# A decoder layer on one core: the opening in 27 slots, head-pair folds beside the first self-attention

## The chip, the cores and the metric

One core of a Trainium2 chip runs the whole layer for eight batches in one program. The metric is the device time of one execution in microseconds (us). The core's engines run side by side and meet only at semaphores: TensorE (PE in the profile), VectorE (DVE), ScalarE (ACT), GpSimd (POOL) and SyncE (SP), which issues the DMAs.

## The reference

```python
x = x + self_attention(layernorm(x), wq, wk, wv, wo)      # 16 heads of 16, causal, 256 tokens
x = x + cross_attention(layernorm(x), ctx, Wq, w_kc_q, w_kc_kv, W_qr, W_kr, Wo)
        # 16 heads; q through four matrices, keys and values from one latent ctx (1601 x 64), rotated
x = x + ffn(layernorm(x), w_gate, w_up, w_down)           # weights rounded to -1, 0, 1 times a scale
```

x is (8, 256, 256) and ctx (8, 1601, 64), all float32. The matrices around the latent do not depend on x, so the kernel multiplies them out once ("folds") into two small matrices for each pair of heads.

## The kernel before

A batch takes four quarters (four heads each) of 13 steps, one step for each 128 keys. Beside a quarter's scores and contexts TensorE computes the *chunks* of the next one, 32 matmuls of 402 keys whose row maxima VectorE takes, and pieces of the next batch's self-attention and of the last batch's feed-forward. The end of the last batch is written out apart; it stands so in the kernel before and after, and the diff leaves it alone.

This case is about what comes before the first score of batch 0, where no earlier batch gives cover. Every engine runs its own program in the order in which the code is written, so a wait holds all that follows on that engine. The opening has these parts:

- Transposes of wq, wk, wv and wo (L1607, L1615).
- Eight folds, one for each pair of heads (`fold(hp, stage)`): stage 0 transposes W_kr and Wo (L1654, L1657), stage 1 makes the first product (L1663, L1664), stage 2 the second (L1670, L1671), stage 3 the two results M and N (L1678, L1681). ScalarE copies the result of each stage out of PSUM. The inputs lie in two sets of buffers, filled by 13 DMAs a pair (L472 to L478).
- Feed-forward weights, three matrices: sum of magnitudes (L1233), scale (L1621 on TensorE, L1237, L1239), rounding (L1245 to L1249), all on VectorE, then 16 transposes and four ScalarE copies (L1644).
- Self-attention of batch 0 in 12 groups n: scores `s{n}` (L1368, L1369), maxima `m{n}` (L1059), exponentials `e{n}` (L769), reciprocals `r{n}` (L1068), GpSimd's scaling `n{n}` (L621), transposes `t{n}` (L1377), and four products with v, `pv{g}` (L1386, L1387). The output projection `op` is L1437, the second layer norm's transposes `x2T` L1446, the key transposes `k0` to `k3` L1455.
- Query projection (L1517), 32 chunks (L1528) with their maxima (L1159), the maxima turned into a row (L1535, DMA L445), first score (L1545).

The order is a table of slots. TensorE and ScalarE walk through 34 slots; slot s runs stage s mod 4 of fold s // 4, then a feed-forward piece, then the names that `FIRST_PE` or `FIRST_ACT` give for it. Self-attention starts in slot 14, and `s{n}` stands in slot 16 + n. The query projection and the chunks follow when all slots are done. VectorE prepares all three feed-forward matrices first, then does its part of self-attention; GpSimd rotates the latent (`rope`), then scales.

Of the kernel before, what the change touches and what calls it, by code (L numbers as in the profile page):

```python
# [23 lines left out]
F32 = mybir.dt.float32  # L24
# [116 lines left out]
A_FIRST_PE = ["x1T", "kq", "v"]  # L141
for _n in range(GROUPS):
    A_FIRST_PE.append(f"s{_n}")
    if _n >= 4 and _n % 3 == 1:
        A_FIRST_PE.append(f"pv{_n // 3 - 1}")
    if _n >= 1:
        A_FIRST_PE.append(f"t{_n - 1}")
A_FIRST_PE += ["t11", "pv3", "op", "x2T", "k0", "k1", "k2", "k3"]
A_FIRST_DVE = ["lna", "m0"]
for _n in range(1, GROUPS):  # L150
    A_FIRST_DVE += [f"r{_n - 1}", f"m{_n}"]
A_FIRST_DVE += ["r11", "op", "k0", "k1", "k2", "k3"]
A_FIRST_POOL = ["lna", "mask", *(f"n{_n}" for _n in range(GROUPS)), "lnb"]
# [22 lines left out]
A_FIRST = 12  # L176
SLOTS = A_FIRST + 22
FIRST_PE = plan(x1T=14, kq=15, v=15, **{f"s{n}": 16 + n for n in range(GROUPS)})
for _n in range(GROUPS):
# [1643 lines left out]
```

## Time and profile before

| | |
|---|---|
| median of 3 runs | 1683.32 us (1681.89 to 1685.53) |
| the profiled execution | 1685.9 us, of which the span is 1684.2 |
| first score of batch 0 | 176.67 us after the span's start |
| busy over the span | PE 1597.0 us (95%), DVE 971.6, ACT 886.3, POOL 1093.3 |

A row of the timeline gives start, busy time, engine, line and tile; "x4" merges four like instructions. The engine's name with q is its instruction queue, PEld the weight loads. PEclk is the granted clock of TensorE as a share of 2.4 GHz. All times are us from the start of the span.

### The profile page before, as it was taken

The page shows a single profiled execution, that of the slowest core. Times are in us where ns is not written, and L with a number is a line of the kernel's source. Part 1 is how long each engine was busy: PE and PEld are TensorE (multiplying, and loading weights), DVE is VectorE, ACT ScalarE, POOL GpSimd, SP SyncE. Part 2 cuts the span into 40 slices and gives each one's busy share as a digit, 9 for nine tenths or more (in the row PEclk, how much of TensorE's full clock was granted, in tenths as well). Part 3 has the DMA queues.
Part 4 walks back from the last instruction along what each step waited for, and adds up shares of the span by engine and source line. Part 5 has one row for each costly group of instructions (what it writes and reads, how often), then busy time and mean ns, then how long its engine had stood idle before and what let it go on. Part 6 is the DMA issues. An engine that isn't in the chain of part 4 may idle for free.

```text
span 1684.2 us, 23878 instructions
## 1 busy us (share of the span) xinstructions
PE 1597.0 (95%) x7919; PEld 978.0 (58%) x7934; DVE 971.6 (58%) x1861; ACT 886.3 (53%) x1998; POOL 1093.3 (65%) x1000
## 2 busy tenths in 40 slices
PE   5888999999999999999999999999999999999996
PEld 3554556656665656566665656656665666556543
DVE  5214565655567565666567465665557565675645
ACT  2552456554655456555555456555556455554463
POOL 3120586668766786568766786568767686676772
PEclk9897899999999999999999999999999999999998
DMA  7320000000000000000000000000000000000000
GB/s 176 92 61 1 0 8 1 24 7 8 7 23 14 7 7 9 16 14 7 7 23 7 14 8 1 23 14 7 7 23 7 14 7 1 7 14 7 14 7 13
DMA packets 59029, 29.88 MB, mean 18 GB/s; under 512 B 39324, under 2 KB 54684, under 8 KB 58908
## 3 DMA queue, kind: packets, MB, share of 16 engines
q1 hardware_dynamic: 58908, 28.36, 6.3%
q8 instruction: 65, 1.06, 0.3%
q14 instruction: 56, 0.46, 0.1%
HBM read 25.86 MB, written 2.22 MB: 17 GB/s over the span
## 4 chain that ended last, share of the span: by engine, by line
PE 73%; issue 13%; ACT 6%; POOL 4%; DVE 2%; DMA 1%; SPq 0%; ACTq 0%; POOLq 0%
PE p_pv L1555 19%; PE p_mx L1528 10%; PE p_sc L1545 10%; PE p_sc L1546 8%; PE p_side L1368 6%; PE p_side L1469 3%; PE p_mx L1517 3%; ACT ps L769 2%; POOL acc L652 2%; PE p_side L1377 2%; PE p_side L1406 2%; PE p_side L1437 1%; ACT probs L905 1%; PE p_mx L1564 1%; PE p_side L1386 1%
## 5 line engine op out<-in xcount | busy, mean ns | idle before, releaser
L1159 DVE TENSOR_REDUCE pmax<-p_mx 128x1 f32<-128x402 f32 x1024 | 546.7, 571 | 316.8 <-PE p_mx L1528 305.0
L652 POOL TENSOR_TENSOR acc<-acc,probs 128x512 f32<-128x512 f32 x512 | 639.8, 1278 | 91.3 <-ACT probs L905 90.1
L905 ACT ACTIVATE probs<-p_sc 128x512 f32<-128x512 f32 (+1 forms) x832 | 468.9, 597 | 408.3 <-PE p_sc L1546 407.3
L1555 PE MATMUL p_pv<-probs,kv 128*64 128x512 f32 (+1 forms) x1664 | 406.4, 606 | 0.0
L1545 PE MATMUL p_sc<-Q,K 128*128 128x512 f32 (+1 forms) x832 | 372.0, 447 | 3.6 <-ACT probs L905 2.4
L1528 PE MATMUL p_mx<-K,Q 128*128 128x402 f32 x1024 | 334.5, 371 | 6.1 <-ACT sums L745 2.4
L1546 PE MATMUL p_sc<-Q,K 128*128 128x512 f32 (+1 forms) x832 | 328.8, 395 | 0.0
L1528 PEld LDWEIGHTS p_mx<-K,Q 128*128 128x128 f32 x1024 | 182.1, 190 | 173.5 <-issue 117.3
L621 POOL TENSOR_TENSOR ps<-ps,s_inv 128x512 f32<-128x512 f32 x96 | 119.7, 1247 | 133.6 <-DVE s_inv L1068 133.1
L1555 PEld LDWEIGHTS p_pv<-probs,kv 128*64 128x64 f32 (+1 forms) x1664 | 99.6, 136 | 182.8 <-issue 130.9
L1545 PEld LDWEIGHTS p_sc<-Q,K 128*128 128x128 f32 (+1 forms) x832 | 153.8, 185 | 74.2 <-ACT probs L905 23.1
L1546 PEld LDWEIGHTS p_sc<-Q,K 128*128 128x128 f32 (+1 forms) x832 | 154.5, 186 | 9.4
L1179 DVE TENSOR_TENSOR acc<-acc,probs 128x1024 f32<-128x1024 f32 (+1 forms) x95 | 135.8, 1430 | 27.5 <-ACT probs L905 14.3
L1368 PE MATMUL p_side<-kTs,qm 128*128 128x256 f32 (+1 forms) x512 | 121.9, 353 | 29.4 <-ACT ps L769 27.7
L1059 DVE TENSOR_REDUCE s_nm<-p_side 128x2 f32<-128x512 f32 (+1 forms) x96 | 66.4, 692 | 115.9 <-PE p_side L1369 115.6
L1368 PEld LDWEIGHTS p_side<-kTs,qm 128*128 128x128 f32 x512 | 78.6, 190 | 57.0 <-ACT ps L769 38.2
L769 ACT ACTIVATE ps<-p_side,s_nm 128x128 f32<-128x128 f32 (+1 forms) x256 | 103.9, 419 | 2.0 <-DVE s_nm L1059 1.8
L649 POOL TENSOR_TENSOR acc<-probs 128x512 f32<-128x512 f32 x64 | 80.3, 1275 | 25.4 <-ACT probs L905 25.4
L627 POOL CAST Q<-Q 64x1024 fp32r<-64x1024 f32 x32 | 33.0, 1030 | 97.7 <-ACT Q L745 97.7
L745 ACT ACTIVATE pT<-p_side 128x512 f32<-128x512 f32 (+2 forms) x105 | 62.7, 597 | 52.5 <-PE p_side L1377 50.3
L1151 DVE TENSOR_TENSOR Q<-p_mx,Q 64x512 fp32r<-64x512 f32 x64 | 44.1, 690 | 62.8 <-ACT Q L745 62.3
L574 POOL TENSOR_SCALAR ln_vea<-ln_mva 128x2 f32<-128x2 f32 x8 | 1.9, 231 | 105.5 <-DVE ln_mva L1043 105.5
(270 smaller groups left out, 1699.3 us busy)
## 6 DMA issues: line engine op xcount, KB each, us to landing
sums<-r_dram SPq DMA_DIRECT2D x62, 128.0 KB, 2.9
kv_in<-in_ctx_dram SPq DMA_DIRECT2D x8, 384.0 KB
x_in<-in_x_dram SPq DMA_DIRECT2D x8, 256.0 KB, 3.4
out_dram<-xn SPq DMA_DIRECT2D x7, 256.0 KB, 2.2
qm<-in_L_ffn_w_gate_dram SPq DMA_DIRECT2D x2, 512.0 KB, 4.6
probs<-in_L_xattn_Wq_dram SPq DMA_DIRECT2D x8, 128.0 KB, 2.2
probs<-in_L_xattn_Wo_dram SPq DMA_DIRECT2D x8, 128.0 KB, 2.4
ctxT<-in_L_xattn_Wq_dram SPq DMA_DIRECT2D x8, 128.0 KB, 2.2
```

What stands on the lines that cost most here:

```text
L621: pool.tensor_tensor(v, v, s_inv[:, n, 0:nh].unsqueeze(2).to_broadcast([P, nh, w]), ALU.mult).then_inc(s_norm, 1)
L649: pool.tensor_tensor(a[:, cs], probs[:, slot(b, q, 0), cs], probs[:, slot(b, q, 1), cs], ALU.add).then_inc(add_pool[s], 1)
L652: pool.tensor_tensor(a[:, cs], a[:, cs], probs[:, slot(b, q, t), cs], ALU.add).then_inc(add_pool[s], 1)
L769: ins = act.activation(ps[n % 2][:, j * w:(j + 1) * w], a_bank(f"s{n}")[:, j * w:(j + 1) * w], ACT.Exp, bias=s_nm[:, n, j:j + 1], accum_ou ...
L905: act.activation(probs[0:m, slot(b, q, t), s * QC:(s + 1) * QC], p_sc[0:m, s, :], ACT.Exp).then_inc(p_ready[s], 1)
L1159: dve.tensor_reduce(pmax[q % 2][:, c // 4, c % 4:c % 4 + 1], m_bank("mx", b, q, c)[:, 0:CH], AX.X, ALU.max).then_inc(m_out[M_BANK["mx", b, ...
L1179: dve.tensor_tensor(a[0:m, :], a[0:m, :], probs[0:m, slot(b, q, t), :], ALU.add).then_inc(add_dve, 1)
L1368: pe.matmul(o[:, j * w:(j + 1) * w], qm[:, h, qt * P:(qt + 1) * P], kTs[:, h // 8, 0:w], start=True, stop=False)
L1528: pe.matmul(m_bank("mx", b, q, c)[:, 0:CH], Q1[q % 2][:, r * P:(r + 1) * P], K1[bp][:, CH_AT[k]:CH_AT[k] + CH], start=True, stop=True).the ...
L1545: pe.matmul(p_sc[0:m, s, :], K1[bp][:, ks], Q1[q % 2][:, cs], start=True, stop=False)
L1546: pe.matmul(p_sc[0:m, s, :], K2[bp][:, ks], Q2[q % 2][:, cs], start=False, stop=True).then_inc(sc_full[s], 1)
L1555: ins = pe.matmul(p_pv[s * DC:(s + 1) * DC, :], kv[bp][0:m, t, 0:DC], probs[0:m, slot(b, q, t), s * QC:(s + 1) * QC], start=t == 0, stop=t ...
```

## The change

The opening gets 27 slots, and self-attention begins in slot 1. A slot now runs its names first, then the folds, then a feed-forward piece. Fold hp has stage 1 in slot 3 hp + 1, stages 0 and 2 in slot 3 hp + 3 and stage 3 in slot 3 hp + 5, so that a slot holds one stage, or stages 0 and 2 together. `s{n}` stands in slot 4 + n and `t{n}` two slots behind it, ahead of the next scores. `k0` to `k3` move up between the last groups. The query projection is in slot 21 and the chunks, seven a slot, in slots 22 to 26, with the last two folds between them. Stage 1's results are copied by VectorE for the first six folds. The rounding of the feed-forward weights moves from VectorE to GpSimd and is spread, like the rotation, between the groups. Folds have three sets of input buffers; batch 0's x is loaded first; batch 1's x and latent wait for the last fold, since x's buffer now holds stage 1's results.

```diff
+FIRST_PE = {1: ["x1T"], 2: ["kq"], 3: ["v"]}
+for _n in range(GROUPS + 2):
...
+    if _n >= 2:
+        FIRST_PE[4 + _n].append(f"t{_n - 2}")
+        FIRST_ACT[4 + _n].append(f"t{_n - 2}")
+    if _n < GROUPS:
+        FIRST_PE[4 + _n].append(f"s{_n}")
+        FIRST_ACT[4 + _n] += [f"e{_n}"] if _n else []
+        FIRST_DVE[4 + _n] += ([f"r{_n - 1}"] if _n else []) + ([f"m{_n}"] if _n else [])
...
+FIRST_PE |= {18: ["pv3", "k2"], 19: ["op", "k3"], 20: ["x2T"]}
+FIRST_ACT |= {18: ["pv3", "k2"], 19: ["x2", "k3"], 20: ["x2T"]}
+SLOTS = 27
+FOLD_SETS = 3
...
+    for _after, _stages in ((1, (1,)), (3, (0, 2)), (5, (3,))):
...
+FOLD_DVE = 6
+FIRST_QUERIES = 21
+FIRST_CHUNKS = {22 + n: range(7 * n, min(7 * n + 7, NPC)) for n in range(5)}
+FF_TOT_AT = {6: 0, 11: 1, 16: 2}
+FF_T_AT = {8: 0, 13: 1, 18: 2}
...
@@ -500,17 +516,19 @@
+            load_x(0, 0)
             for name, w in (("wq", wq), ("wk", wk), ("wv", wv)):
...
+            fold_loads(2)
             for m in range(1, 3):
+                fold_loads(m + 2)
                 ff_loads(m)
-                fold_loads(m + 1)
-            for hp in range(4, NH // 2):
+            for hp in range(5, NH // 2):
                 fold_loads(hp)
+            sp.wait_ge(fold_mn, NH // 2)
             load_x(1, 1)
...
+            def ff_quantise(m, c):
+                k = 4 * m + 2 * c
+                pool.wait_ge(ffw_chain, 4 * m + 5)
...
+                pool.tensor_scalar(ff_w[c][:, :], ff_w[c][:, :], f_s[:, 9 + m:10 + m], MAGIC, ALU.mult, ALU.add).then_inc(ffw_sc, 1)
+                pool.wait_ge(ffw_sc, k + 1)
+                pool.tensor_scalar(ff_w[c][:, :], ff_w[c][:, :], MAGIC + 1.0, MAGIC - 1.0, ALU.min, ALU.max).then_inc(ffw_sc, 1)
+                pool.wait_ge(ffw_sc, k + 2)
+                pool.tensor_scalar(ff_q[c], ff_w[c][:, :], -MAGIC, 1.0, ALU.add, ALU.mult).then_inc(ffw_q, 1)
...
             for s in range(SLOTS):
-                if s < FOLD_STAGES * (NH // 2):
-                    fold(*divmod(s, FOLD_STAGES))
+                for name in FIRST_PE.get(s, ()):
+                    a_side(0, 0, name)
+                if s == FIRST_QUERIES:
+                    pe.wait_ge(fold_mne, 2)
+                    pe.wait_ge(ffw_te, 12)
+                    query_proj(0, 0, 0)
+                if s in FIRST_CHUNKS:
+                    pe.wait_ge(rows_set, 1)
+                    pe.wait_ge(fold_a2e, 14)
+                    for c in FIRST_CHUNKS[s]:
+                        chunk(0, 0, 0, c)
+                for hp, stage in FOLD_AT.get(s, ()):
+                    fold(hp, stage)
```

TensorE's order between a group's scores and the next, before: scores (L1368, L1369), the transposes of the group ahead, one fold stage, and the next scores.

```order
L1369 MATMUL p_side<-causal,identb 128x128
L1377 MATMUL p_side<-ident,ps 128x128 x4
L1654 MATMUL p_sc<-ident,ctxT 64x128
L1657 MATMUL p_sc<-ident,ctxT 128x128 x4
L1368 MATMUL p_side<-kTs,qm 128x256
```

The same place in the changed kernel (slots 6 and 7; L1413 and L1414 are the scores, L1422 the transposes, L1697 and L1700 stage 0, L1716 and L1717 stage 2, L1668 the feed-forward total):

```order
L1414 MATMUL p_side<-causal,identb 128x128
L1697 MATMUL p_sc<-ident,probs 64x128
L1700 MATMUL p_sc<-ident,probs 128x128 x4
L1716 MATMUL p_pv<-x_in,probs 64x256
L1717 MATMUL p_pv<-x_in,probs 64x256
L1716 MATMUL p_mx<-x_1,probs 64x256
L1717 MATMUL p_mx<-x_1,probs 64x256
L1668 MATMUL p_mx<-f_s,ones 128x1
L1422 MATMUL p_side<-ident,ps 128x128 x4
```

The fold stages now stand right behind the scores, and the transposes behind them are those of two groups back. The end of TensorE's opening, before (stage 3 of the last fold, then L1446, L1455, L1517, L1528 as named above):

```order
L1681 MATMUL p_sc<-acc,ctxT 64x256
L1446 MATMUL p_side<-ident,xn 128x128 x4
L1455 MATMUL p_side<-ident,kv 128x128 x12
L1455 MATMUL p_side<-ident,kv 128x65
L1517 MATMUL p_mx<-x2T,M 128x256 x4
L1528 MATMUL p_mx<-K_0,Q_0 128x402 x32
L1535 MATMUL p_mx<-ident,nmax 8x128
```

And in the changed kernel, from slot 22 on (L1573 the chunks, L1709 and L1710 stage 1, L1724 and L1727 stage 3):

```order
L1573 MATMUL p_mx<-K_0,Q_0 128x402 x7
L1709 MATMUL p_pv<-probs 128x256
L1710 MATMUL p_pv<-probs 64x256
L1709 MATMUL p_side<-probs 128x256
L1710 MATMUL p_side<-probs 64x256
L1573 MATMUL p_mx<-K_0,Q_0 128x402 x7
L1724 MATMUL p_sc<-probs 128x64 x2
L1727 MATMUL p_sc<-probs 64x256
```

The 32 chunks are no longer one run: seven, a fold stage, seven, a stage, seven, two stages, eleven, a stage. On GpSimd the part from the scaling of group 1 on was one run of scalings (L621), the rotation having gone ahead; now the rounding of half a matrix (L727, L729, L731) follows the third scaling (L639), and further halves and pieces of the rotation follow single ones:

```order
L639 TENSOR_TENSOR ps<-ps,s_inv 128x512 x3
L727 TENSOR_SCALAR probs<-probs,f_s 128x1024
L729 TENSOR_SCALAR probs<-probs 128x1024
L731 TENSOR_SCALAR ctxT<-probs 128x1024
L639 TENSOR_TENSOR ps<-ps,s_inv 128x512
```

The order of SyncE's last loads has not moved (W_kr, then batch 1's x and latent, then the row of maxima), but the x load now waits for the last fold on TensorE.

## Rows read from the trace of the kernel before

**Rows 1.** Busy time by stretch: window, length, busy per engine (instructions), PEclk, DMA share, GB/s.
```profile
0.00:176.60 176.60, 138.90 (x655) 84.62 (x656) 64.28 (x111) 69.25 (x202) 32.93 (x51) 0.87 0.31 78
...
77.00:127.00 50.00, 45.48 (x280) 27.83 (x281) 9.48 (x22) 28.21 (x103) 14.57 (x12) 1.00 0.19 51
...
157.00:173.40 16.40, 14.99 (x33) 8.69 (x33) 15.75 (x33) 0.00 (x0) 0.17 (x1) 0.55 0.00 0
...
173.40:179.00 5.60, 5.60 (x14) 4.10 (x15) 0.00 (x0) 0.89 (x3) 0.00 (x0) 0.50 0.00 1
```

**Rows 2.** Timeline of the opening: start us, us, engine, line, operation [idle before <-releaser].
```profile
13.21 1.94 PE L1607 MATMUL p_side<-ident,ps 128*128 128x128 f32 x8 [13.21 <-DMA acc<-in_L_attn_wo_dram]
...
19.28 0.60 ACT L745 ACTIVATE woP<-p_side 128x512 f32<-128x512 f32 x1 [0.35 <-PE p_side L1615]
...
69.40 1.99 PE L1406 MATMUL p_side<-x1T,wkT 128*128 128x256 f32 x8
```

**Rows 3.** Timeline, TensorE between two heads' softmaxes, 94 to 107 us.
```profile
94.44 0.66 PE L1386 MATMUL p_side<-pT,vs 128*32 128x256 f32 x8
...
95.85 0.66 PE L1377 MATMUL p_side<-ident,ps 128*128 128x128 f32 x4 [0.53 <-ACT attT L745]
...
96.34 0.60 PE L1663 MATMUL p_pv<-ctxT 128*128 128x256 f32 x2
...
98.65 0.70 PE L1368 MATMUL p_side<-kTs,qm 128*128 128x256 f32 x2
...
100.32 0.65 PE L1670 MATMUL p_pv<-probs,ctxT 128*64 128x256 f32 x2
...
102.62 0.49 PE L1368 MATMUL p_side<-kTs,qm 128*128 128x128 f32 x2
...
104.53 0.66 PE L1678 MATMUL p_sc<-probs 64*128 64x64 f32 x4
...
106.86 0.70 PE L1368 MATMUL p_side<-kTs,qm 128*128 128x256 f32 x2
```

**Rows 4.** Timeline, quantising the feed-forward weights; the last is from the lines of POOL.
```profile
29.15 2.59 DVE L1249 TENSOR_SCALAR qm<-qm 128x1024 bf16<-128x1024 f32 x1
...
43.04 0.69 DVE L1249 TENSOR_SCALAR qm<-qm 128x1024 bf16<-128x1024 f32 x1
...
44.23 2.17 ACT L745 ACTIVATE wuT<-p_side 128x512 bf16<-128x512 bf16 x4
...
L678 POOL TENSOR_SCALAR qm<-qm,f_s 128x1024 f32<-128x1024 f32 x14 | 15.7, 1124 | 11.5 <-DVE f_s L1139 11.5
```

**Rows 5.** Timeline, TensorE around two stalls.
```profile
53.77 1.11 PE L1678 MATMUL p_sc<-probs 64*128 64x64 f32 x4
...
57.95 0.29 PE L1644 MATMUL p_side<-identb,pT 128*128 128x128 bf16 x1
...
130.44 0.63 PE L1377 MATMUL p_side<-ident,ps 128*128 128x128 f32 x4 [2.46 <-POOL ps L621]
```

**Rows 6.** Timeline, from the output projection to the first score, and one later query projection.
```profile
20.91 1.46 SPq L439 DMA_DIRECT2D kv_in<-in_ctx_dram  x1
...
137.86 3.72 PE L1437 MATMUL p_side<-woP,attT 128*128 128x256 f32 x16
...
146.51 1.08 PE L1446 MATMUL p_side<-ident,xn 128*128 128x128 f32 x4 [2.60 <-ACT xn L750]
...
156.99 0.79 PE L1528 MATMUL p_mx<-K,Q 128*128 128x402 f32 x3 [2.15 <-issue]
...
157.44 15.56 DVE L1159 TENSOR_REDUCE pmax<-p_mx 128x1 f32<-128x402 f32 x32 [0.56 <-PE p_mx L1528]
...
174.09 0.74 SPq L445 DMA_DIRECT2D Q<-nmaxT  x1
...
176.67 0.99 PE L1545 MATMUL p_sc<-Q,K 128*128 128x512 f32 x1
...
219.32 1.95 PE L1517 MATMUL p_mx<-x2T,M 128*128 128x256 f32 x8
```

More of the change, by code:

```diff
@@ L139 @@
 D_POOL = plan(lnf=10, xq=16, h0=43, h1=46)
[L141 to L153, printed above, removed]
+FIRST_PE = {1: ["x1T"], 2: ["kq"], 3: ["v"]}
@@ new lines @@
+FOLD_DVE = 6
[3 more added lines that the diff above has]
+FF_T_AT = {8: 0, 13: 1, 18: 2}
+FF_DVE_AT = {5: [(0, "sum")], 6: [(0, "scale")], 10: [(1, "sum")], 11: [(1, "scale")], 15: [(2, "sum")], 16: [(2, "scale")]}
+A_FIRST_PE = [name for s in range(SLOTS) for name in FIRST_PE.get(s, ())]
+A_FIRST_POOL = ["lna", "mask", "n0", "n1", "n2", "f00", "n3", "f01", "n4", "rope0", "n5", "rope1", "n6", "rope2", "n7", "f10", "n8", "f11", "rope3", *(f"n{_n}" for _n in range(9, GROUPS)), "f20", "f21", "lnb"]
@@ new lines, in ff_prepare @@
+            def ff_prepare(m, part):
+                if part == "sum":
+                    dve.wait_ge(ffw_loaded, 32 * (m + 1))
+                    for c in range(2):
+                        dve.tensor_reduce(wsum[:, 2 * m + c:2 * m + c + 1], ff_w[c][:, :], AX.X, ALU.add, apply_absolute_value=True).then_inc(ffw_chain, 1)
+                    dve.wait_ge(ffw_chain, 4 * m + 3)
+                    dve.tensor_tensor(f_s[:, 6 + m:7 + m], wsum[:, 2 * m:2 * m + 1], wsum[:, 2 * m + 1:2 * m + 2], ALU.add).then_inc(ffw_sum, 1)
+                else:
+                    dve.wait_ge(ffw_tot, m + 1)
+                    dve.tensor_scalar(wsc[:, m:m + 1], p_mx[:, 0, m:m + 1], 1.0 / (FF * DM), Q_EPS, ALU.mult, ALU.add).then_inc(ffw_chain, 1)
+                    dve.wait_ge(ffw_chain, 4 * m + 4)
+                    dve.reciprocal(f_s[:, 9 + m:10 + m], wsc[:, m:m + 1]).then_inc(ffw_chain, 1)
+                    dve.wait_ge(ffw_chain, 4 * m + 5)
@@ new lines, in fold_first @@
+            def fold_first(hp):
+                for a in range(2):
+                    dve.wait_ge(fold_a1, hp * 2 + a + 1)
+                    dve.tensor_copy(f_a1[a][:, 0, :], fold_bank(hp, a)[:, 0:DM])
+                    dve.tensor_copy(f_a1[a][0:DCQ - P, 1, :], fold_bank(hp, a)[0:DCQ - P, DM:2 * DM]).then_inc(fold_a1e, 1)
+            for s in range(SLOTS):
+                for name in FIRST_DVE.get(s, ()):
+                    a_side(0, 0, name)
+                for hp, stage in FOLD_AT.get(s, ()):
+                    if stage == 1 and hp < FOLD_DVE:
+                        fold_first(hp)
+                if s == FIRST_QUERIES:
+                    q_lows(0, 0)
+                for c in FIRST_CHUNKS.get(s, ()):
+                    chunk_max(0, 0, c)
+                if s == 0:
+                    set_rows()
+                    dve.wait_ge(cst, 15)
+                for m, part in FF_DVE_AT.get(s, ()):
+                    ff_prepare(m, part)
```

194 lines of the change are left out of this document (88 added, 106 removed).

## The prediction, made before the changed kernel ran

> **What bounds the kernel now.** I read the stretches first: in the 176.6 us ahead of the first score TensorE is busy 138.9 us, so 37.7 us are idle, and its clock is 0.87 of 2.4 GHz [rows 1]. In the rest of the run, 1507.5 us, it hardly stops, and the order there is not changed. So whatever the opening gives up comes off the end, one for one, and I forecast only the time of the first score, now 176.67 [rows 6].
>
> Then the timeline of the opening. TensorE starts at 13.21, when the last of the small weights has landed [rows 2]. In the attention groups (77 to 127) it is busy 45.5 of 50 us at full clock [rows 1]: there is little to win there. What is to be won lies behind: from the output projection at 137.86 to the first score, 38.8 us pass, and 16.4 of them are the 32 chunks, one maximum of VectorE each 0.486 us (15.56 by 32), TensorE at 0.55 of its clock [rows 1, 6]. The folds that could fill that time have been done by then. The other prize is the time up to the first scores, at 77 us [rows 1], in which folds, the feed-forward weights and nothing of the attention chain run.
>
> **The change, step by step.** The work on TensorE is the same, so I add up the new slots, at the prices of the old rows.
>
> *Start to slot 4.* x is loaded first, so slots 1 to 3 need the small weights (13.21) and what follows them: the transposes and ScalarE's copies end at 19.9 [rows 2], the two normalisations that I estimate at 1.1 and x1T bring 21.5, stage 1 of fold 0 costs 2.3 to 4 (full or half clock; I take 3.4). The k and q projections take 3.7 by two of the row of 1.99 (less the overlap), v 1.9 [rows 2]; stages 0 and 2 of fold 0 3.0. Sum 33.5; from both sides 31.5 (nothing at half clock, weights 0.5 earlier since 1 MB of feed-forward weights no longer goes ahead) to 36.
>
> *Slots 4 to 18*, from start to start at full clock: a stage 1 costs 98.65 - 96.34 = 2.31, stage 2 2.3 (102.62 - 100.32), stage 3 2.33 (106.86 - 104.53), and stage 0, five transposes, 0.7 by the four of 0.66 [rows 3]. Five of each: 38.2. Scores and transposes: 100.32 - 98.65 = 1.67 for eight groups, 104.53 - 102.62 = 1.91 for four [rows 3], 21.0. Four pv with the wait for ScalarE at 95.85 - 94.44 = 1.41 [rows 3]: 5.6. k0 to k2 at 0.66, and one wait of 0.7 for a bank: 2.7. Three rounds of feed-forward transposes, bound by four copies of 2.17 [rows 4]: 6.6, and their totals 1.1. Sum 75.2.
>
> Is TensorE really the bound there? Between two scores stand maxima, exponentials and handoffs, some 2.5 us; the cover is now a stage of 2.3 and the transposes, or two stages of 3.0. Before, stage 0 alone (0.7) covered a quarter of the groups. I take nothing more, and 0.5 a slot as the other bound (rival 4).
>
> GpSimd must round matrix 0 before slot 8 can end. One instruction of this shape takes 1.12 [rows 4]; three with handoffs make 3.3 for half a matrix. The scale is ready at the start of slot 7; f00, n3, f01 then end 5.5 into slot 8, TensorE's own work there at 3.9: a wait of 1.6, and by the same count 0.5 in slot 13. Slot 18 has time enough. Slots 4 to 18 are then 77.3.
>
> *Slots 19 to 21.* From the output projection to x2T 146.51 - 137.86 = 8.65 [rows 6], and k3 and a stage of fold 6 lie inside it; x2T 0.7, stage 3 2.3, query projection 1.95 [rows 6], stages 0 and 2 3.0, then the queries' way over ScalarE and VectorE to the first chunk, 2.15 [rows 6] plus 0.4, since ScalarE first empties fold 6's banks. Sum 19.2.
>
> *Slots 22 to 26.* TensorE is three banks ahead of VectorE, so seven chunks take four maxima and some 0.7, 2.65; four times 10.6, the last four 1.95, stages 2.31 + 2.33 + 3.0 + 2.33 [rows 3]: 22.5.
>
> *To the first score.* SyncE waits for the last fold, then issues x and latent of batch 1 (0.5 + 0.5 + 1.46 [rows 6]) ahead of the row of maxima, which is ready 1.1 us after the fold. Before, issue to score took 176.67 - 174.09 = 2.58 [rows 6], under a query projection at half clock. Now 2.45 + 2.58 = 5.0, of which the query projection covers three.
>
> The sum is 33.5 + 77.3 + 19.2 + 22.5 + 5.0 = 157.5.
>
> *The clock* is what the sum lacks. After stalls of 2.2 to 2.5 us TensorE's stages ran at 1.2 GHz: a stage 3 took 57.95 - 53.77 = 4.2, not 2.33, and the second stall is that ahead of 130.44 [rows 5]. From 157 to 179 it stayed down (0.55, 0.50 [rows 1]). The new order has four stalls of 1.6 to 2.5: in slot 8, ahead of x2T, ahead of chunk 0, and at the end. I charge 1.6, 2.0, half of the 10 us of stages between the chunks, and 1.0: 9.6. From both sides: nothing if none of them brings it down, 22 if all from slot 20 on runs at half clock. Half for the chunks, since a stage is as dense as the work of 77 to 127 at 1.00 and the chunks are as thin as those at 0.55 [rows 1].
>
> First score at 157.5 + 9.6 = 167.1, 9.6 earlier. The profiled execution would take 1685.9 - 9.6 = 1676.3; the median is 2.6 below it, so **1673.7 us**.
>
> What could come back later in batch 0? Its x and latent of batch 1 are now loaded at the last moment, but x is first read after the first scores (a layer norm on VectorE) and should land ahead of that; I take nothing.
>
> A rule to weigh on the last step: the Trainium skill, "DMA: Bandwidth & Descriptors", section "Queues, rings and completion order", says that descriptors on a ring start in order, so the 4 KB row would also wait for the 640 KB ahead. By that the first score would come about 0.6 later; the trace has one busy queue, but no row of before shows the row behind a large load.
>
> **The rivals.**
> 1. *The clock holds between the chunks.* The folds fill the gaps in which it was lost; for it speaks 77 to 127 at 1.00 [rows 1]. Only x2T and the end lose 1 or so: first score 158.5, **1665**.
> 2. *The clock stays down from slot 20 on.* For it: in this part of the old opening it read 0.55 and 0.50, and the second stretch has a whole query projection in it [rows 1]. Costs 22: first score 179.5, **1686**, or 1681 where only the stages inside the chunks are slow too. The same skill, "TensorE: Matmul & The Clock Gate", section "A second HAM failure mode: psum-queue depth-cycling", describes such a loss in a loop that steps through PSUM banks.
> 3. *Slower: GpSimd becomes the bound.* VectorE's third rounding instruction took 2.59 beside GpSimd's rotation, 0.69 without it [rows 4]. If each of GpSimd's 12 instructions ahead of slots 8 and 13 is held up as long, +1.9, TensorE waits 22 more there: first score 189, **1696**. It decides from 0.8 us each. Against it: most of VectorE's work in these slots reads PSUM or one operand. The skill's "SBUF — State Buffer", section "Who interferes with whom", says such instructions leave GpSimd alone; by it the price stays at 3.3.
> 4. *Handoffs bind every slot*, 0.5 each over 15 slots: first score 174.6, **1681**.
>
> **How the numbers follow.** Forecast 0.48, rival 1 0.27, rival 2 0.10, rival 3 0.08, rival 4 0.07. 0.2% is 3.4 us, about what a measurement of this kernel can tell. Faster: the first two and some of rivals 2 and 4, 0.80; same 0.12; slower 0.08. The range takes in rivals 1 and 4 and the mild end of rival 2: 1662 to 1683.
>
> **What would show it.** Right: first scores of attention near 33, the output projection near 111, chunk 0 near 133, first score near 167; TensorE waiting for GpSimd in slot 8 by one or two us; the row of maxima issued behind batch 1's loads. Stages of 4 us between the chunks show the half clock, stages of 2.3 rival 1. GpSimd's rounding above 2 us an instruction shows rival 3. Wrong altogether: a wait for a fold's 13 DMAs, since SyncE issues each set behind the feed-forward loads, which wait for the rounding; I count 3 us of slack for fold 5.

## The result: 1674.95 us, 9 us less than before

| | before | changed |
|---|---|---|
| median of 20 runs each | 1684.3 us | 1674.95 us (1672.34 to 1683.21) |
| ratio, 95% interval | | 0.9947 (0.9938 to 0.9956) |
| profiled execution, its span | 1684.2 us | 1673.2 us |
| first score of batch 0 | 176.67 us | 165.98 us |

The ratio says 8.9 us less (7.4 to 10.4), the two traces 11.0, and 10.7 of these stand ahead of the first score. So nothing was given back later, and the opening is the whole story. These are its marks in the changed kernel, the rows that answer to [rows 2], [rows 5] and [rows 6]: start, busy time, engine, line, operation and, in brackets, the idle time ahead and what ended it. L1652 transposes the small weights, L1413 is the scores of the attention groups, L1688 the feed-forward transposes, L1482 the output projection, L1491 x2T, L1573 the chunks, L1580 the maxima's transpose, L1590 the first score.

```profile
13.22 1.94 PE L1652 MATMUL p_side<-ident,ps 128*128 128x128 f32 x8 [13.22 <-DMA acc<-in_L_attn_wo_dram]
...
32.01 0.49 PE L1413 MATMUL p_side<-kTs,qm 128*128 128x128 f32 x2
...
34.50 0.70 PE L1709 MATMUL p_pv<-probs 128*128 128x256 f32 x2 [0.95 <-DMA probs<-in_L_xattn_W_kr_dram]
...
54.78 0.62 PE L1688 MATMUL p_mx<-identb,ctxT 128*128 128x128 bf16 x8 [1.50 <-POOL ctxT L731]
...
83.31 0.62 PE L1688 MATMUL p_mx<-identb,ctxT 128*128 128x128 bf16 x8 [0.76 <-POOL ctxT L731]
...
108.70 3.67 PE L1482 MATMUL p_side<-woP,attT 128*128 128x256 f32 x16
...
117.59 0.66 PE L1491 MATMUL p_side<-ident,xn 128*128 128x128 f32 x4 [2.89 <-DVE K L1117]
...
122.35 3.30 PE L1562 MATMUL p_mx<-x2T,M 128*128 128x256 f32 x8
...
131.07 0.79 PE L1573 MATMUL p_mx<-K,Q 128*128 128x402 f32 x3 [2.58 <-DVE Q L1186]
...
160.91 0.38 PE L1580 MATMUL p_mx<-ident,nmax 128*8 128x128 f32 x1
...
165.98 0.47 PE L1590 MATMUL p_sc<-Q,K 128*128 128x512 f32 x1 [0.47 <-issue]
```

The first attention score comes at 32.0 (77 before), the output projection at 108.70 (137.86 before), 29.2 us earlier. From there to the first score it was 38.8 us, and now it is 57.3. **The opening gained 29.2 us ahead of the output projection and lost 18.5 behind it.** What moved behind it is the reason: seven stages of 2.3 us and two of 0.7 stand there now, and before only one stage of 2.3 [rows 3]; that is 15.2 us more work, less 2 us for the key transposes that went ahead. The stretch grew by more than the work put into it. On balance nothing was hidden behind VectorE's maxima, although that was where the prediction's text saw the prize.

The stretches show how. Columns: window, length, busy time of PE, PEld, DVE, ACT, POOL (instructions), granted clock, DMA share, GB/s.

```profile
34.00:60.00 26.00, 22.95 (x134) 14.00 (x135) 9.35 (x23) 13.07 (x45) 14.35 (x16) 0.94 0.46 129
...
108.70:131.00 22.30, 16.90 (x65) 10.60 (x62) 3.29 (x8) 6.84 (x18) 2.40 (x5) 0.85 0.04 10
...
131.00:161.00 30.00, 28.64 (x78) 14.71 (x78) 16.03 (x33) 3.46 (x10) 0.10 (x1) 0.68 0.00 1
...
161.00:166.00 5.00, 4.09 (x10) 2.58 (x9) 0.00 (x0) 0.79 (x3) 0.00 (x0) 0.50 0.57 135
```

```profile
131.07 0.79 PE L1573 MATMUL p_mx<-K,Q 128*128 128x402 f32 x3 [2.58 <-DVE Q L1186]
...
131.53 3.48 DVE L1194 TENSOR_REDUCE pmax<-p_mx 128x1 f32<-128x402 f32 x7 [0.72 <-PE p_mx L1573]
...
134.11 1.05 PE L1709 MATMUL p_pv<-probs 128*128 128x256 f32 x2
...
137.30 1.12 PE L1710 MATMUL p_side<-probs 128*64 128x256 f32 x2
...
138.34 0.96 PE L1573 MATMUL p_mx<-K,Q 128*128 128x402 f32 x3
...
138.97 3.48 DVE L1194 TENSOR_REDUCE pmax<-p_mx 128x1 f32<-128x402 f32 x7 [3.96 <-PE p_mx L1573]
...
141.43 0.66 PE L1724 MATMUL p_sc<-probs 64*128 64x64 f32 x4
...
144.05 1.11 PE L1727 MATMUL p_sc<-probs 128*64 128x256 f32 x2
...
145.10 3.52 PE L1573 MATMUL p_mx<-K,Q 128*128 128x402 f32 x7
...
145.84 3.48 DVE L1194 TENSOR_REDUCE pmax<-p_mx 128x1 f32<-128x402 f32 x7 [3.39 <-PE p_mx L1573]
...
152.09 5.41 DVE L1194 TENSOR_REDUCE pmax<-p_mx 128x1 f32<-128x402 f32 x11 [2.78 <-PE p_mx L1573]
```

A block of four matmul pairs takes 4.2 us at half clock (134.11 to 138.34) or 3.7 where its first quarter still runs at full clock (141.43 to 145.10). VectorE's seven maxima take 3.48 and run dry before the block ends, so it idles 3.96, 3.39 and 2.78 us; then TensorE, three banks ahead at most, waits for VectorE during the chunks. Each starves the other in turn, and the clock stays down.

### The profile page after: what moved, and what is told of

The parts are those of the page before. It is cut to its first block, busy times and chain, and to the rows that moved or that the text cites. A ratio compares the mean times of both kernels' runs of the same rounds, so it can differ in the third digit from the quotient of the medians.

```text
span 1673.2 us, 23887 instructions
## 1 busy us (share of the span) xinstructions
PE 1592.6 (95%) x7919; PEld 973.8 (58%) x7934; DVE 964.4 (58%) x1867; ACT 878.9 (53%) x1974; POOL 1111.0 (66%) x1018
## 4 chain that ended last, share of the span: by engine, by line
PE 72%; issue 13%; POOL 6%; ACT 6%; SPq 2%; DVE 2%; DMA 0%; ACTq 0%; POOLq 0%
PE p_pv L1600 19%; PE p_mx L1573 10%; PE p_sc L1590 10%; PE p_sc L1591 9%; PE p_side L1413 6%; PE p_side L1514 3%; PE p_mx L1562 3%; POOL acc L670 2%; ACT ps L803 2%; PE p_side L1422 2%; PE p_side L1482 1%; PE p_side L1451 1%; ACT probs L939 1%; PE p_mx L1609 1%; PE p_side L1431 1%
## 5 line engine op out<-in xcount | busy, mean ns | idle before, releaser
L1590 PE MATMUL p_sc<-Q,K 128*128 128x512 f32 (+1 forms) x832 | 371.2, 446 | 4.4 <-ACT probs L939 2.7
L1573 PE MATMUL p_mx<-K,Q 128*128 128x402 f32 x1024 | 333.2, 367 | 7.4 <-DVE Q L1186 3.7
L1591 PE MATMUL p_sc<-Q,K 128*128 128x512 f32 (+1 forms) x832 | 328.3, 395 | 0.0
L1573 PEld LDWEIGHTS p_mx<-K,Q 128*128 128x128 f32 x1024 | 180.4, 189 | 175.9 <-issue 119.7
L639 POOL TENSOR_TENSOR ps<-ps,s_inv 128x512 f32<-128x512 f32 x96 | 119.8, 1248 | 124.7 <-DVE s_inv L1103 124.2
L1590 PEld LDWEIGHTS p_sc<-Q,K 128*128 128x128 f32 (+1 forms) x832 | 153.4, 184 | 75.4 <-ACT probs L939 23.3
L1591 PEld LDWEIGHTS p_sc<-Q,K 128*128 128x128 f32 (+1 forms) x832 | 154.2, 185 | 9.3
L1413 PE MATMUL p_side<-kTs,qm 128*128 128x256 f32 (+1 forms) x512 | 121.2, 352 | 25.4 <-ACT ps L803 25.1
L1413 PEld LDWEIGHTS p_side<-kTs,qm 128*128 128x128 f32 x512 | 78.9, 191 | 49.6 <-ACT ps L803 34.1
L667 POOL TENSOR_TENSOR acc<-probs 128x512 f32<-128x512 f32 x64 | 80.2, 1273 | 25.4 <-ACT probs L939 25.4
```

The costliest lines, as they stand in the source:

```text
L639: pool.tensor_tensor(v, v, s_inv[:, n, 0:nh].unsqueeze(2).to_broadcast([P, nh, w]), ALU.mult).then_inc(s_norm, 1)
L667: pool.tensor_tensor(a[:, cs], probs[:, slot(b, q, 0), cs], probs[:, slot(b, q, 1), cs], ALU.add).then_inc(add_pool[s], 1)
L1413: pe.matmul(o[:, j * w:(j + 1) * w], qm[:, h, qt * P:(qt + 1) * P], kTs[:, h // 8, 0:w], start=True, stop=False)
L1573: pe.matmul(m_bank("mx", b, q, c)[:, 0:CH], Q1[q % 2][:, r * P:(r + 1) * P], K1[bp][:, CH_AT[k]:CH_AT[k] + CH], start=True, stop=True).the ...
L1590: pe.matmul(p_sc[0:m, s, :], K1[bp][:, ks], Q1[q % 2][:, cs], start=True, stop=False)
L1591: pe.matmul(p_sc[0:m, s, :], K2[bp][:, ks], Q2[q % 2][:, cs], start=False, stop=True).then_inc(sc_full[s], 1)
```

## The experiments

Each was timed against the kernel before in five rounds. A difference from the changed kernel, in us, is the difference of two such ratios times 1684. Positions come from one profiled execution each, and they scatter with the clock: the eight kernels with the same instructions as far as the output projection (the changed one, folds_first, filled, loads_late, stage_ahead, filled_thin, queries_ahead, fine) reach it at 108.70 to 113.55 us, and where the chunks are as in the changed kernel (the changed one, loads_late, scalar_copies, stage_ahead, round_vector, transposes_later) the stretch from chunk 0 to the maxima's transpose takes 26.5 to 32.2. So verdicts go by the ratios, and a stretch speaks where it leaves that scatter.

| kernel | ratio to before (95%) | output projection to chunk 0 | chunk 0 to the maxima's transpose | to the first score |
|---|---|---|---|---|
| changed | 0.9947 (0.9938 to 0.9956) | 22.4 | 29.8 | 5.1 |
| folds_first | 0.9923 (0.9911 to 0.9935) | 31.1 | 16.4 | 3.3 |
| filled | 0.9957 (0.9944 to 0.9970) | 22.3 | 30.3 | 4.8 |
| loads_late | 0.9950 (0.9931 to 0.9969) | 22.3 | 32.2 | 4.0 |
| scalar_copies | 0.9939 (0.9927 to 0.9951) | 22.4 | 26.5 | 5.1 |
| stage_ahead | 0.9926 (0.9914 to 0.9939) | 19.8 | 26.7 | 5.0 |
| filled_thin | 0.9901 (0.9886 to 0.9916) | 19.0 | 23.9 | 5.2 |
| queries_ahead | 0.9920 (0.9908 to 0.9932) | 21.6 | 25.4 | 5.0 |
| fine | 0.9867 (0.9854 to 0.9881) | 16.1 | 21.9 | 3.3 |
| round_vector | 0.9976 (0.9967 to 0.9985) | 22.4 | 27.9 | 5.0 |
| transposes_later | 0.9929 (0.9917 to 0.9942) | 22.4 | 26.5 | 5.1 |
| fine_full | 0.9815 (0.9802 to 0.9829) | 15.6 | 19.0 | 2.6 |
| bare_chunks | 0.9879 (0.9862 to 0.9897) | 26.5 | 16.4 | 3.3 |

**folds_first: the chunks in one run behind the folds.**

```diff
-SLOTS = 27
+SLOTS = 28
-FIRST_CHUNKS = {22 + n: range(7 * n, min(7 * n + 7, NPC)) for n in range(5)}
+FIRST_CHUNKS = {27: range(NPC)}
```

> Edit: slots 22 to 26 hold only the stages of folds 6 and 7, and all 32 chunks follow in one run in a slot of their own, as in the kernel before. My theory says that the interleaving hides the stages behind VectorE's maxima: the chunks alone take 16.4 us (as before), the four slots of stages about 10 us at full clock and up to 13 us with waits for the copies, and slots 22 to 26 took 29.8 us in the changed kernel, where the stages ran at half clock. So it must come out close, because the stages alone may run at full clock: first score 1 to 2 us earlier or later than 165.98, the ratio to before 0.994 to 0.996. If the interleaving is what the gain comes from (rival: the folds as cover of the chunks are the prize, as the prediction's reading of the stretch says), the stages' 10 us come back in full: first score 172 to 176, ratio 0.998 to 1.001.

Measured 0.9923, some 4 us better than the changed kernel, outside the ratios that either side expected. The first score of the profiled execution, at 164.24, is 1.7 us earlier, as the first side had it, although its output projection came 4.7 us later than in the changed kernel's trace. The interleaving as the change made it does not only hide nothing, it costs. The stages of slots 22 to 26 ran at full clock (blocks of 2.3 us), and then the chunks in one run:

```profile
133.71 0.67 PE L1709 MATMUL p_pv<-probs 128*128 128x256 f32 x2 [0.56 <-ACT probs L779]
...
136.09 0.66 PE L1724 MATMUL p_sc<-probs 64*128 64x64 f32 x4
...
144.52 0.81 PE L1573 MATMUL p_mx<-K,Q 128*128 128x402 f32 x3
...
160.95 0.37 PE L1580 MATMUL p_mx<-ident,nmax 128*8 128x128 f32 x1 [1.07 <-DVE nmax L1202]
```

The whole from the output projection to the first score took 50.8 us (54.0 to 58.6 with the chunks interleaved as in the changed kernel and nothing else moved behind the projection). Chunk 0's wait of 2.58 was gone, since fold work lay in it. And batch 1's loads had long been issued when the row of maxima came: 1.8 of the 6.5 us less stand in the last stretch, behind the chunks.

**filled and filled_thin: work that nobody reads, in TensorE's waits.** The first edit, and below it the two lines that the second changes:

```diff
+            def fill(o, count):
+                for _ in range(count):
+                    pe.matmul(o[:, 0:256], ident[:, :], x1T[:, 0, :], start=True, stop=True)
...
+                    if s == FIRST_QUERIES + 1:
+                        pe.wait_ge(side_out[A_BANK["op"]], a_at(0, "op"))
+                        fill(p_side[:, 0, :], FILL_QUERIES)
                     for c in FIRST_CHUNKS[s]:
                         chunk(0, 0, 0, c)
+                        fill(p_side[:, 0, :], FILL_CHUNK)
...
+                if s == 19:
+                    pe.wait_ge(ffw_te, 12)
+                    fill(p_mx[:, 1, :], FILL_X2T)
```
```diff
-                    pe.matmul(o[:, 0:256], ident[:, :], x1T[:, 0, :], start=True, stop=True)
+                    pe.transpose(o[:, 0:P], ones[:, :], ident[:, :])
-FILL_X2T, FILL_QUERIES, FILL_CHUNK = 10, 9, 1
+FILL_X2T, FILL_QUERIES, FILL_CHUNK = 16, 14, 1
```

> Edit: TensorE's idle time is filled with matmuls whose result nobody reads (128x128 by 128x256, 0.25 us at full clock): 10 behind slot 19 ahead of x2T, 9 ahead of chunk 0, one behind each chunk. If the half clock of 118 to 165 follows from TensorE's idle time there (my theory), the granted clock stays at 1.00, stages take 2.3 instead of 4.2 us, query projections 1.9 instead of 3.3 to 3.8: first score 154 to 158 instead of 165.98, ratio to before 0.988 to 0.990. Rival: the clock falls for another reason (the chunks' own kind of matmul, or a budget spent), so the stages stay at 4 us and the fillers come on top: first score 166 to 175.

> Edit: as in the filled kernel, but each filler is one transpose of 128x128 (0.165 us at full clock) in place of a matmul of 0.46: 16 ahead of x2T, 14 ahead of chunk 0, one behind each chunk. The filled kernel kept the clock at 1.00 from the output projection on, and yet took 57.4 us from there to the first score, as the changed kernel did (57.3), since 51 fillers took 24 us of TensorE. With 62 of 0.165 that fit into the waits the theory says 45 to 49 us, ratio to before 0.987 to 0.990. Rival: one transpose behind a chunk (0.33 us of work in 0.49) is too thin to keep the clock; then the stages take 4 us again and 56 to 60 us come out, ratio 0.994 to 0.997.

```profile
139.34 0.53 PE L1574 MATMUL p_mx<-K,Q 128*128 128x402 f32 x1
139.71 0.60 PE L1733 MATMUL p_side<-x1T,ident 128*128 128x256 f32 x2
140.15 0.59 PE L1710 MATMUL p_pv<-probs 128*128 128x256 f32 x2
140.67 0.65 PE L1711 MATMUL p_pv<-probs 128*64 128x256 f32 x2
141.25 0.70 PE L1710 MATMUL p_side<-probs 128*128 128x256 f32 x2
141.87 0.65 PE L1711 MATMUL p_side<-probs 128*64 128x256 f32 x2
142.45 0.45 PE L1574 MATMUL p_mx<-K,Q 128*128 128x402 f32 x1
```

The same stage takes 2.3 us here, not 4.2. With fillers of the right size the time followed too: 0.9901, 7.7 us less than the changed kernel for work that does nothing. From the output projection on filled_thin reads, in three stretches (to chunk 0, to the maxima's transpose, to the first score):

```profile
111.50:130.50 19.00, 17.37 (x96) 11.88 (x92) 3.29 (x8) 6.84 (x18) 2.25 (x5) 1.00 0.05 13
130.50:154.40 23.90, 23.86 (x110) 13.86 (x110) 16.02 (x33) 3.45 (x10) 0.25 (x1) 1.00 0.00 1
154.40:159.60 5.20, 2.30 (x11) 1.58 (x10) 0.00 (x0) 0.79 (x3) 0.00 (x0) 0.98 0.59 130
```

So the half clock of this stretch comes from TensorE's idle time in it, and not from the chunks' kind of matmul; that pair of runs shows it, and fine_full below, with real work in place of fillers, agrees.

**loads_late: batch 1's x and latent behind the row of maxima.**

```diff
-            sp.wait_ge(fold_mn, NH // 2)
-            load_x(1, 1)
-            load_kv(1)
-
             shift_row(0, 0)
+            sp.wait_ge(fold_mn, NH // 2)
+            load_x(1, 1)
+            load_kv(1)
```

> Edit: batch 1's x and latent are issued behind the row of maxima instead of ahead of it. The prediction priced the wait in front of the row at 2.45 us, of which the query projection covers most. In the trace of the changed kernel the first score follows the end of that projection by 0.47 us, so my theory gives at most 0.5 us: first score 165.3 to 166.0, ratio to before 0.994 to 0.995. Rival: the loads ahead of the row are on the path in full, 2 us or more earlier. A second rival: the 640 KB ahead of the row held its landing up by 0.6 us; then issue to landing falls from about 3.2 to 2.6 us, visible in the trace though not in the time.

0.9950: nothing, as the theory had it, because at half clock the query projection covers the loads. The first score (172.14) follows that projection without idle time, so this kernel cannot show whether the row landed earlier. Its profiled execution took 1681 us, as one other of its six did; four took 1672 to 1674. The mean clock was 0.981 in the two and 0.986 to 0.988 in the four, and the stretch with the chunks took 32.2 us, the clock near one half throughout. That is the mild form of rival 2 of the prediction, in a few executions. But of the 6.2 us by which its first score came later than in the changed kernel's trace, 4.9 lie ahead of the output projection (113.55 against 108.70), so the chunks are only a part of it. Two of the changed kernel's twenty, 1683 us at a mean clock of 0.980, look the same; they have no trace.

```profile
135.80:168.10 32.30, 31.68 (x77) 16.12 (x77) 16.02 (x33) 3.46 (x10) 0.11 (x1) 0.56 0.00 1
```

**scalar_copies: ScalarE copies all of stage 1's results.**

```diff
-FOLD_DVE = 6
+FOLD_DVE = 0
```

> Edit: ScalarE copies stage 1's results in all eight folds, as in the kernel before, instead of VectorE in the first six. If the move to VectorE matters, ScalarE, which also does exponentials and all other copies, is late for the transposes and pv behind: four copies of some 0.3 us in six slots, 2 to 5 us later in all (first score 168 to 171, ratio 0.996 to 0.998). Rival: ScalarE has room (879 of 1673 us busy, idle in most slots), nothing changes: within 0.5 us of 165.98, ratio 0.994 to 0.995.

No difference that can be measured (0.9939 against 0.9947). This part of the change was worth nothing.

**stage_ahead and queries_ahead: real work in the two waits of 2.9 and 2.6 us.** The first moves stage 3 of fold 5 ahead of x2T, the second lets ScalarE copy the queries before fold 6's results:

```diff
+FOLD_AT[19].append(FOLD_AT[20].pop(0))
```
```diff
+                if s == FIRST_QUERIES:
+                    q_highs(0, 0)
                 for hp, stage in FOLD_AT.get(s, ()):
                     fold(hp, stage)
                 if s in FF_T_AT:
                     ff_transposed(FF_T_AT[s])
-                if s == FIRST_QUERIES:
-                    q_highs(0, 0)
```

> Edit: stage 3 of fold 5 moves from slot 20, behind x2T, to the end of slot 19, ahead of it, where TensorE waits 2.9 us for the second layer norm. By the theory of idle time it fills 2.3 us of that wait and keeps the clock up for what follows (query projection 2.0 instead of 3.0 to 3.3, x2T 0.7 instead of 0.9): from the output projection to chunk 0 18 to 19 us instead of 22.4, the ratio to before 0.991 to 0.993. Rival: only the place of the wait moves, because the queries' own way sets chunk 0: 22 us again, ratio 0.994 to 0.995. Second rival: the 2.3 us come, but the clock falls anyway at chunk 0's wait: 20 us, ratio 0.993.

> Edit: in slot 21 ScalarE copies the query projection's result ahead of the results of fold 6's stages 0 and 2, as VectorE and chunk 0 wait for it, instead of behind them. The wait of 2.58 us ahead of chunk 0 should fall to 0.5 or less, and with it the reason for the low clock there: from the output projection to chunk 0 20 us instead of 22.4 (theory), ratio to before 0.992 to 0.994. Rival: the copies of fold 6 come late instead, and TensorE waits for them ahead of the chunks (the chunks wait for fold 6's bank): nothing gained, ratio 0.994 to 0.995.

Both pay, 3.5 and 4.5 us. Each took its wait away (2.89 to 0.58, 2.58 to 0.51), and neither alone kept the clock: in stage_ahead the query projection still took 2.96, behind a wait of 1.26 for x2T's copy, and the 19.8 us are the second rival's 20 rather than the 18 to 19 that I had expected. In queries_ahead chunk 0 came after 21.6 us, not the 20 of the theory: the clock was 0.51 from 120 to 130, but it was up once the chunks began.

**fine: both, and the last folds cut into single matmuls.** Stages 1 to 3 become four pieces each of 0.6 us; the chunks' loop takes one behind each second chunk:

```diff
+FINE = [(7, 1), (6, 3), (7, 2), (7, 0), (7, 3)]
+FINE_AT = [*range(1, 25, 2), *range(24, 31)]
...
                         chunk(0, 0, 0, c)
+                        if c in FINE_AT and pieces_left:
+                            hp, stage, n = pieces_left.pop(0)
+                            if stage == 0:
+                                fold(hp, stage)
+                            else:
+                                piece(hp, stage, n)
```

> Edit: the moves of stage_ahead and queries_ahead together, and folds 6 and 7 cut into pieces of 0.6 us that stand one behind every second chunk, so that TensorE has about 0.46 us of work for each 0.486 us of VectorE's maxima. If idle time is what costs the clock and blocks of 2.3 us are what starve VectorE (it idled 10.9 us between the runs of maxima), the stretch of chunks takes 17 us with the folds inside it, all at full clock: from the output projection to the first score 38 to 42 us instead of 57.3, ratio to before 0.983 to 0.986. Rival: the clock stays low in the chunks whatever stands between them, so TensorE's 16 us of work become 25 to 28 and bind: 47 to 50 us, ratio 0.988 to 0.991.

0.9867, 13.5 us less than the changed kernel, a little above the 0.983 to 0.986 of the theory; output projection to first score 41.3, as it had it. Chunks and ten microseconds of folds now share 21.9 us, below the scatter of the changed order.

**round_vector and transposes_later: the change's move of the rounding.** The first rounds on VectorE again, right behind each scale; the second only lets TensorE come later:

```diff
                     dve.wait_ge(ffw_chain, 4 * m + 5)
+                    for c in range(2):
...
+                        dve.tensor_scalar(ff_w[c][:, :], ff_w[c][:, :], f_s[:, 9 + m:10 + m], MAGIC, ALU.mult, ALU.add).then_inc(ffw_sc, 1)
...
+                        dve.tensor_scalar(ff_q[c], ff_w[c][:, :], MAGIC, None, ALU.subtract).then_inc(ffw_q, 1)
```
```diff
-FF_T_AT = {8: 0, 13: 1, 18: 2}
+FF_T_AT = {9: 0, 14: 1, 18: 2}
```

> Edit: the rounding of the feed-forward weights goes back to VectorE, right behind each scale, in one piece of six instructions a matrix (0.69 us each alone, up to 2.6 beside GpSimd's rotation, as in the kernel before). If the move to GpSimd is a part of the gain, VectorE is 4 to 8 us behind with the maxima of two groups in slots 7, 12 and 17, and TensorE waits for them: slots 4 to 18 take 82 to 90 us instead of 76.7, ratio to before 0.998 to 1.003. Rival: VectorE has the room (it idles more than half of these slots), and GpSimd's late halves, 1.5 and 0.8 us of wait for TensorE, go away: 1 to 3 us faster than the changed kernel, ratio 0.993 to 0.994.

> Edit: the transposes of feed-forward matrices 0 and 1 move from slots 8 and 13 to 9 and 14, where GpSimd has rounded both halves. My theory prices the wait of 1.5 us in slot 8, the low clock behind it (stages of 1.1 where 0.65 is usual, some 2 us) and the wait of 0.76 in slot 13: 3 to 4 us earlier at the output projection, ratio to before 0.9925 to 0.9935. Rival: the slots are bound by the handoffs of the attention groups, and TensorE, without the transposes in slot 8, waits for them: 0 to 1 us, ratio 0.994 to 0.995.

Rounding on VectorE costs 4.9 us: slots 4 to 18 take 83.6 us, against 76.7 to 78.7 in the eight kernels named above. So the move to GpSimd is a part of the gain, half as much as the whole. Its price was the wait in slot 8 and the low clock behind it. With the transposes a slot later that wait is gone, slots 4 to 18 take 73.2, at least 3.5 us less, and the clock reads 1.00 throughout 34 to 110; the ratio gives 3.0.

**fine_full and bare_chunks: everything together, and one thing taken out of it.** To fine, fine_full adds the later transposes, the late loads, stage 0 of fold 6 ahead of the query projection, stage 0 of fold 7 ahead of the second half of its stage 2, and pieces to the end of the chunks; bare_chunks puts the stages of folds 6 and 7 back in blocks ahead of chunk 0.

```diff
-FINE = [(7, 1), (6, 3), (7, 2), (7, 0), (7, 3)]
-FINE_AT = [*range(1, 25, 2), *range(24, 31)]
+FINE = [(7, 1), (6, 3), (7, 0), (7, 2), (7, 3)]
+FINE_AT = [0, *range(1, 32, 2)]
...
+FOLD_AT[20].append(FOLD_AT[21].pop(0))
...
```
```diff
-SLOTS = 23
+SLOTS = 24
...
-FIRST_CHUNKS = {22: range(NPC)}
+FIRST_CHUNKS = {23: range(NPC)}
...
-            pieces_left = [(hp, stage, n) for hp, stage in FINE for n in range(1 if stage == 0 else 4)]
-            pieces_left.insert(10, pieces_left.pop(8))
+            pieces_left = []
```

> Edit: the fine kernel, and in it: one piece of fold 7 or 6 behind chunk 0 and every odd chunk to the last, so that none of the run is bare; stage 0 of fold 7 ahead of the second half of stage 2; stage 0 of fold 6 between x2T and the query projection; batch 1's loads behind the row of maxima; the feed-forward transposes one slot later. In the fine kernel's trace the clock fell at 143, behind a wait of 0.66 for ScalarE and into four chunks without pieces, and the query projection took 3.7 us instead of 2.0. Theory: from the output projection to the first score 37 to 39 us instead of 41.3, the slots ahead 2 to 4 us shorter, ratio to before 0.981 to 0.984. Rival: the row of maxima's own way (transpose, ScalarE, DMA, 3.2 us) now sets the first score, and the pieces behind the last chunks only add to it: ratio 0.985 to 0.987, as the fine kernel.

> Edit: the kernel fine_full with one thing changed: the stages of folds 6 and 7 stand in whole blocks ahead of chunk 0, and the 32 chunks are one bare run. It prices the thin interleaving alone. In fine_full the chunks with the pieces between them take 19.0 us (chunk 0 at 121.87, the maxima's transpose at 140.90) at full clock, and the first score follows at 143.45. Theory: the stages take 10 us at full clock and 1 to 2 us of waits for copies, the bare chunks 16.4 us, and the low clock they leave behind makes the query projection 3.7 instead of 2.0: first score 9 to 12 us later, ratio to before 0.987 to 0.989. Rival: what fine_full gained came from the other edits (the stage ahead of x2T, the queries ahead, the later transposes), and the interleaving hides little, since VectorE's maxima were slowed or the stages overlap the chunk wait either way: 0 to 5 us later, ratio 0.982 to 0.985.

fine_full is the fastest, median 1653.23 us (1652.00 to 1653.61), 31 us less than before and 22 less than the changed kernel. In its chunks VectorE's thirty last maxima stand in one row beside the folds' pieces, 16.62 us for thirty where 32 bare ones took 15.56 (L1198 the maxima, L1743 and L1745 pieces of stage 1, L1577 the chunks, L1584 the maxima's transpose, L1566 the query projection, 1.96 us again instead of 3.78):

```profile
122.13 0.59 PE L1743 MATMUL p_pv<-probs 128*128 128x256 f32 x2
...
122.37 0.54 PE L1577 MATMUL p_mx<-K,Q 128*128 128x402 f32 x1
...
122.84 0.65 PE L1745 MATMUL p_pv<-probs 128*64 128x256 f32 x2
...
123.41 0.63 PE L1577 MATMUL p_mx<-K,Q 128*128 128x402 f32 x2
...
123.88 0.59 PE L1743 MATMUL p_side<-probs 128*128 128x256 f32 x2
...
123.90 16.62 DVE L1198 TENSOR_REDUCE pmax<-p_mx 128x1 f32<-128x402 f32 x30 [0.38 <-PE p_mx L1577]
...
140.66 0.18 DVE L1206 TENSOR_REDUCE nmax<-pmax 128x8 f32<-128x32 f32 x1
...
140.90 0.27 PE L1584 MATMUL p_mx<-ident,nmax 128*8 128x128 f32 x1 [0.71 <-DVE nmax L1206]
...
141.01 1.96 PE L1566 MATMUL p_mx<-x2T,M 128*128 128x256 f32 x8
```

```profile
110.00:121.80 11.80, 10.10 (x46) 5.31 (x44) 3.29 (x8) 5.97 (x16) 2.51 (x5) 1.00 0.00 1
121.80:141.00 19.20, 18.42 (x78) 10.27 (x79) 17.04 (x33) 4.00 (x12) 0.00 (x0) 1.00 0.00 1
```

TensorE is busy 18.42 of 19.20 us there, at full clock.

With the same folds in blocks ahead of bare chunks the first score comes 9.9 us later (153.39 against 143.45), and the ratio 10.8. That is the worth of the interleaving, once its pieces are nearly as small as what they stand beside: ten us of folds lengthened the chunks from 16.4 to 19.0, and chunk 0 came 10.9 us sooner behind the output projection. A little of it, 0.7 us, is the last stretch, with the query projection at full clock.

## Why the prediction was right, and where it wasn't

**The total** was 1.3 us off, and the first score 1.1. The terms erred both ways, by up to 2.3 us, so that the total came so close is in part luck. Against 33.5, 78.9, 21.2, 27.5 and 6.0 us (each with its part of the clock) stand 32.0, 76.7, 22.4, 29.8 and 5.1.

**Up to slot 4:** 32.0 for 33.5. Stage 1 of fold 0 ran at full speed here. In folds_first, with the same instructions, it took 4.2 us, and slot 4 began at 34.8. My 31.5 to 36 covers both; which one comes is not the kernel's to say.

**Slots 4 to 18:** 76.7 for 78.9. TensorE was the bound, as I had it. Rival 4 (handoffs in every slot, 7.5 us in all) is refuted by transposes_later: its slots 4 to 18 took 73.2 us, less than the 75.2 that I had summed up for TensorE's own work alone. The wait for GpSimd was 1.50 and 0.76 (1.6 and 0.5 forecast), and its rounding took 1.04 to 1.12 us an instruction, so rival 3 did not occur. What I had not seen is a wait of 0.95 for fold 1's DMAs at 34.50. I had named such a wait as what would make the prediction wrong altogether, and had looked for it at fold 5.

**Slots 19 to 21** took 1.2 us more than I gave. The stage and the query projection behind the wait of 2.89 cost 3.2 us of clock, not 2.0.

**Slots 22 to 26 are the term that missed most**, 29.8 for 27.5. The clock's part was right: the four blocks took 4.2, 3.7, 3.2 and 4.2 us, 5.3 more than at full clock, for 5.0. The 2.65 for a run of seven chunks were too few: 3.0 to 3.3 here (131.07 to 134.11 is the first), and 2.94 at full clock in stage_ahead (138.09 to 141.03). **The step that failed is the reading behind it**, that "what is to be won lies behind" the output projection, in a time that the folds "could fill". My own sum said otherwise: with the projection near 111 and the first score near 167 that stretch was to grow from 38.8 us to 56. Measured, the chunks took 14.6 us in their four runs, 1.8 less than bare, and the blocks between them lost 5.3 to the clock. So the folds filled none of it on balance, and all the gain came from ahead of the projection, where I had seen one prize of two. folds_first shows that the blocks of 2.3 us made the kernel slower than no filling at all.

**To the first score** 5.1 for 6.0. The row of maxima was issued behind batch 1's loads, as said. In filled_thin, with the query projection done at 157.2 and the row behind the loads, issue to score took 3.30 us (156.26 to 159.56); in fine_full, with the loads behind it, 1.95 (141.50 to 143.45). The queue and the 4 KB are the same.

In filled_thin (L449 to L456 the loads of batch 1, L462 the row, L1591 the first score):

```profile
154.49 0.38 SPq L449 DMA_DIRECT2D x_in<-in_x_dram  x1
...
155.43 0.73 SPq L456 DMA_DIRECT2D kv_in<-in_ctx_dram  x1
...
156.26 0.74 SPq L462 DMA_DIRECT2D Q<-nmaxT  x1
...
159.56 0.77 PE L1591 MATMUL p_sc<-Q,K 128*128 128x512 f32 x1 [2.36 <-issue]
```

In fine_full (L466 the row, L1594 the first score):

```profile
141.50 0.74 SPq L466 DMA_DIRECT2D Q<-nmaxT  x1
...
143.45 0.47 PE L1594 MATMUL p_sc<-Q,K 128*128 128x512 f32 x1 [0.48 <-issue]
```

So the loads ahead held the row up by 1.35 us, where I had weighed 0.6; by filled, with 2.80 us from issue to score, it was 0.85. The Trainium skill's rule ("DMA: Bandwidth & Descriptors", section "Queues, rings and completion order"), that descriptors on a ring start in order, agrees with that; a row that only moved more slowly beside the loads would look the same here. In the changed kernel the query projection at half clock, 3.78 us, hid most of it.

**Rivals 1 and 2** are each seen in part. In queries_ahead the first two blocks between the chunks took 2.3 us, as in rival 1; in loads_late the clock stood at 0.56 through all the chunks, as in rival 2. The Trainium skill's "TensorE: Matmul & The Clock Gate", section "A second HAM failure mode: psum-queue depth-cycling", tells of short idle times between groups of matmuls that pull the clock down; filled_thin and fine_full, where the same banks are stepped through without these idle times and the clock stays at 1.00, agree with it.

## What to carry to other kernels

Work laid beside another engine's loop must be cut as small as the loop's own steps: blocks of 2.3 us beside maxima of 0.49 us made the two engines take turns, while with pieces of 0.6 us ten us of work cost the chunks 2.6. Look at TensorE's clock before its busy share, since at half clock a stretch reads full; then fill the waits ahead of it (a stage moved, a copy put first), as such a wait can cost as much again in the work behind it (3.2 us behind the one of 2.89 here). And price an interleaving against the same work done one after the other, not against the idle time that it is meant to fill.

## What the runs showed of the hardware beyond that

Identical instructions got different clocks in different executions. The eight kernels of one and the same opening needed 108.7 to 113.6 us for it, and slots 1 to 3 alone ended at 32.0 to 34.9. Where hardly a wait is left to lose the clock in, the scatter looks smaller: fine_full's four runs lie within 1.6 us, the four each of fine, filled_thin and bare_chunks within 3.3, 3.4 and 4.7. Four runs are too few to show it.

In the first 34 us the row of the stretch reads 1.00 in the traces of the changed kernel and of all twelve experiments, also where a stage took 4.2 us (22.00 to 26.24 in folds_first). There the durations tell the clock, not the column.
